# The float32 path of a matmul kernel as a short loop of one-tile steps

### What does this kernel compute?

```python
entities = jnp.einsum('be,le->bl', entity_idxs, W)
s = jnp.sum(entity_idxs, axis=1)
s_safe = jnp.where(s != 0, s, 1.0)
scale = jnp.where(s != 0, 1.0 / s_safe, 1.0)
return entities * scale[:, None]
```

### What does the change do?

The float32 path loads one tile at a time and multiplies it by the 8 groups. PE's part is three copies of an 8-matmul step and a loop around a fourth (head tile 0, head tile 1, the loop, the last tile): 32 matmuls in the program in place of 272. SP's part takes the head first, then a loop over the blocks with 8 steps of two transfers each: 21 transfers in place of 13. One semaphore takes the place of two. No line ahead of the branches at L199, L397 and L452 changes apart from the semaphore's declaration, and DVE's part of the path does not change.

```diff
--- before.py
+++ after.py
@@ -131,7 +131,7 @@
         low_summed = sem("low_summed")
         path_known = sem("path_known")
 
-        full_in = [sem(f"full_in_{s}") for s in range(SLOTS)]
+        full_in = sem("full_in")
         full_used = sem("full_used")
         full_bank = sem("full_bank")
         full_step = sem("full_step")
@@ -197,20 +197,18 @@
 
             sp.wait_ge(path_known, 1)
             with sp.If(sp.value_load(inexact[0:1, 0:1], min_val=0, max_val=1) != 0):
-                def load_full(n, s):
-                    sp.dma_start(w_full[:, s, :, 0:L], w_blocks[n]).then_inc(full_in[s], 16)
-                    sp.dma_start(x_sb[:, s, :, :], x_blocks[n]).then_inc(full_in[s], 16)
-
-                load_full(0, 0)
-                load_full(1, 1)
-                with sp.Fori(1, BLOCKS // 2) as i:
-                    for s in range(SLOTS):
-                        sp.wait_ge(full_used, 2 * i + s - 1)
-                        load_full(2 * i + s, s)
-                sp.wait_ge(full_used, BLOCKS - 1)
+                def load_full(x, w, rows=P):
+                    sp.dma_start(w_full[0:rows, 0, 0, 0:L], w).then_inc(full_in, 16)
+                    sp.dma_start(x_sb[0:rows, 0, 0, :], x).then_inc(full_in, 16)
+
                 for k, (row, rows) in enumerate(head):
-                    sp.dma_start(w_full[0:rows, 0, k, 0:L], w_t[row:row + rows, :]).then_inc(full_in[0], 16)
-                    sp.dma_start(x_sb[0:rows, 0, k, :], x_t[row:row + rows, :]).then_inc(full_in[0], 16)
+                    if k:
+                        sp.wait_ge(full_used, k)
+                    load_full(x_t[row:row + rows, :], w_t[row:row + rows, :], rows)
+                with sp.Fori(0, BLOCKS) as n:
+                    for j in range(T):
+                        sp.wait_ge(full_used, T * n + j + HEAD)
+                        load_full(x_blocks[n, :, j, :], w_blocks[n, :, j, :])
                 sp.wait_ge(y_out, 16 * PIECES)
                 sp.wait_ge(full_ready, BANKS)
                 sp.dma_start(out.rearrange("(b p) l -> p b l", p=P), y[:, :, :]).then_inc(full_out, 16)
@@ -450,27 +448,23 @@
                              stop=True).then_inc(low_summed, 1)
             pe.wait_ge(path_known, 1)
             with pe.If(pe.value_load(inexact[0:1, 0:1], min_val=0, max_val=1) != 0):
-                def product_full(s, j, rows, b, first, last):
-                    return nc.tensor.matmul(acc[:, b, 0:L + 1], x_sb[0:rows, s, j, b * P:(b + 1) * P],
-                                            w_full[0:rows, s, j, :], start=first, stop=last)
-
-                def multiply_full(s, landed, first):
-                    pe.wait_ge(full_in[s], landed)
-                    for j in range(T):
-                        for b in range(BANKS):
-                            mm = product_full(s, j, P, b, first and j == 0, False)
-                    mm.then_inc(full_used, 1)
-
-                multiply_full(0, 32, True)
-                multiply_full(1, 32, False)
-                with pe.Fori(1, BLOCKS // 2) as i:
-                    for s in range(SLOTS):
-                        multiply_full(s, 32 * i + 32, False)
-                pe.wait_ge(full_in[0], 32 * (BLOCKS // 2) + 32 * HEAD)
-                for b in range(BANKS):
-                    for k, (row, rows) in enumerate(head):
-                        mm = product_full(0, k, rows, b, False, k == HEAD - 1)
-                    mm.then_inc(full_bank, 1)
+                def multiply_full(rows=P, first=False, last=False):
+                    for b in range(BANKS):
+                        mm = nc.tensor.matmul(acc[:, b, 0:L + 1], x_sb[0:rows, 0, 0, b * P:(b + 1) * P],
+                                              w_full[0:rows, 0, 0, :], start=first, stop=last)
+                        if last:
+                            mm.then_inc(full_bank, 1)
+                    if not last:
+                        mm.then_inc(full_used, 1)
+
+                for k, (row, rows) in enumerate(head):
+                    pe.wait_ge(full_in, 32 * k + 32)
+                    multiply_full(rows, first=k == 0)
+                with pe.Fori(HEAD, HEAD + BLOCKS * T - 1) as k:
+                    pe.wait_ge(full_in, 32 * k + 32)
+                    multiply_full()
+                pe.wait_ge(full_in, 32 * (HEAD + BLOCKS * T))
+                multiply_full(last=True)
 
 
 def kernel(r_entity_idxs, L0_rec_W):
```

### What did one profiled run look like?

One profiled execution on the slowest core, in us unless ns is written; L12 is line 12 of the kernel. 1 busy time (PEld: TensorE's weight loads), 2 busy tenths in 40 slices (PEclk: granted clock), 3 DMA queues, 4 the chain that ended last, 5 costly groups with the idle time before them and its releaser, 6 DMA issues.

```text
span 154.0 us, 2291 instructions
## 1 busy us (share of the span) xinstructions
PE 133.4 (87%) x785; PEld 76.6 (50%) x785; DVE 90.6 (59%) x93; ACT 80.3 (52%) x103; POOL 0.5 (0%) x8
## 2 busy tenths in 40 slices
PE   0198999989989989989989989989989989999900
PEld 0043656545545545546545545545545545545500
DVE  0443975838538528628727826835845746648950
ACT  3462755464474464465456447437527527556720
POOL 1000000000000000000000000000000000000000
PEclk9999999999999999999999999999999999999985
DMA  5999999999999999999999999999999999999220
GB/s 165 320 417 423 412 429 421 412 422 419 421 421 417 422 422 417 426 419 419 421 421 419 421 419 418 424 417 419 426 417 413 432 417 406 349 348 346 90 61 4
DMA packets 13866, 58.20 MB, mean 378 GB/s; under 512 B 1148, under 2 KB 6480, under 8 KB 8228
## 3 DMA queue, kind: packets, MB, share of 16 engines
q1 hardware_dynamic: 13860, 58.13, 94.2%
HBM read 57.60 MB, written 0.52 MB: 377 GB/s over the span
## 4 chain that ended last, share of the span: by engine, by line
DMA 61%; PE 12%; issue 7%; DVE 6%; ACT 5%; SPq 4%; ACTq 0%; DVEq 0%
DMA x_sb<-x_t 61%; PE acc L414 12%; DVE w_parts L308 4%; ACT w_parts L230 3%; ACT act_out L236 1%; SPq L152 1%; SPq L156 1%; DVE w_rest L301 1%; ACT w_parts L224 1%; SPq L170 1%; SPq L190 0%; DVE y_sum L354 0%; SPq L161 0%; SPq L166 0%; DVE low_max L313 0%
## 5 line engine op out<-in xcount | busy, mean ns | idle before, releaser
L414 PE MATMUL acc<-w_parts,x_sb 128*128 128x385 bf16 (+1 forms) x784 | 133.2, 331 | 13.1 <-DVE w_parts L308 7.8
L414 PEld LDWEIGHTS acc<-w_parts,x_sb 128*128 128x128 bf16 (+1 forms) x784 | 76.6, 99 | 69.4 <-issue 16.1
L236 ACT ACTIVATE act_out<-x_sb 128x2048 bf16<-128x2048 uint16 (+4 forms) x31 | 48.0, 1549 | 42.5 <-DMA x_sb<-x_t 42.5
L313 DVE TENSOR_REDUCE low_max<-x_sb 128x2048 uint16 (+4 forms) x31 | 56.5, 1831 | 1.6 <-DMA x_sb<-x_t 1.6
L301 DVE TENSOR_TENSOR w_rest<-w_raw,w_parts 128x1024 f32<-128x1024 f32 (+2 forms) x14 | 15.2, 1091 | 37.8 <-ACT w_parts L224 37.8
L308 DVE TENSOR_TENSOR w_parts<-w_rest,w_parts 128x1024 bf16<-128x1024 f32 (+2 forms) x14 | 15.2, 1093 | 16.0 <-ACT w_parts L230 16.0
L224 ACT ACTIVATE w_parts<-w_raw 128x1024 bf16<-128x1024 bf16 (+2 forms) x14 | 13.3, 955 | 18.4 <-PE acc L414 12.7
L230 ACT ACTIVATE w_parts<-w_rest 128x1024 bf16<-128x1024 bf16 (+2 forms) x14 | 13.1, 943 | 1.9 <-DVE w_rest L301 1.9
L236 ACT ACTIVATION_READ_ACCUMULATOR act_out<-x_sb (+2 forms) x31 | 5.8, 187 | 0.0
L354 DVE TENSOR_TENSOR y_sum<-acc,y_sum 128x128 f32<-128x128 f32 x16 | 4.4, 280 | 0.8 <-ACT y_sum L269 0.7
L269 ACT ACTIVATE y_sum<-acc 128x128 f32<-128x128 f32 x8 | 2.2, 275 | 3.0 <-PE acc L414 2.9
(11 more groups left out here) (7 smaller groups left out, 0.8 us busy)
## 6 DMA issues: line engine op xcount, KB each, us to landing
x_sb<-x_t SPq DMA_DIRECT2D x46, 1024.0 KB, 16.5
w_raw<-w_t SPq DMA_DIRECT2D x12, 512.0 KB, 12.9
x_sb<-x_t SPq DMA_DIRECT2D x3, 512.0 KB, 9.4
x_sb<-x_t SPq DMA_DIRECT2D x4, 256.0 KB, 7.8
out<-y SPq DMA_DIRECT2D x4, 128.0 KB, 2.2
x_sb<-x_t SPq DMA_DIRECT2D x1, 336.0 KB
w_raw<-w_t SPq DMA_DIRECT2D x1, 64.0 KB
w_raw<-w_t SPq DMA_DIRECT2D x1, 42.0 KB
```

Source lines behind the costliest of these rows:

```text
L236: nc.scalar.activation(act_out[0:rows, buf, 0:tiles * n].rearrange("p (j b) -> p j b", j=tiles), low, ACT.Copy, accum_out=low_max[0:rows, ...
L313: nc.vector.tensor_reduce(low_max[0:rows, bass.ds(col, 1)], low, AX.XY, ALU.max).then_inc(dve_checked, count)
L414: return nc.tensor.matmul(acc[:, b, 0:N], x_top[0:rows, s, j, b * P:(b + 1) * P], w_parts[0:rows, s, j, :], start=first, stop=last)
```

### What were the times without the change?

| what | value |
|---|---|
| median of 3 runs | 155.78 us (155.61 to 155.93) |
| span of the profiled execution, first to last instruction | 154.0 us |
| median less span | 1.75 us |
| PE matmuls | 133.4 us busy, 785 |
| DVE | 90.6 us busy |
| ACT | 80.3 us busy |
| DMA | 58.20 MB, mean 378 GB/s |
| instruction queue q8 | 3 packets within the span, 0.05 MB |

### Faster or slower?

Run time went down by 2.2%.

The changed kernel takes 152.39 us (median of 4 runs, 152.21 to 152.70), the kernel before 155.86 us in the runs beside it: a ratio of 0.9778, 95% interval 0.9762 to 0.9793. 152.2 us were forecast, in a range of 151.7 to 152.8. The profiled execution has a span of 150.4 us and a time of 152.21 us.

The account below looks back on a forecast made before the run. The prediction took the end to wait for PE's 3776 ns branch into code not on hand; at 208 ns it saves 3.57 us, so 155.78 - 3.57 gives 152.2 us, range 151.7 to 152.8 us.

Parts of the forecast that it names:

- The end waits for PE's branch alone: Behind the last computing instruction: PE's flag branch takes 3776 ns, held until its target code has come; the barrier waits.
- The target is on hand after the change: PE's branch: the shorter body puts its target inside the 16 KB page that came at 139.2 us, so no hold.
- The price of a branch to code on hand: PE's branch after the change: 208 ns, taken from PE's own loop branch, saving 3568 ns.
- What is late next: End of kernel: all three drains fall together near 150.2 us; the last store lands 0.2 us ahead of need.
- The rest costs nothing: SP's longer body, the dropped semaphore and the order: costed at nothing, SP's part bounded by PE's 3.7 us for a miss.
- The sum: Whole kernel: span 154.0 - 3.57 = 150.5 us; with the same 1.75 us around it, 152.2 us.
- No gain: Rival: the gain fails to come, through PE or SP; chance 0.05 (0.03 for PE, 0.02 for SP).
- Slower: Rival: SP is held at two jumps in a row, 2 x 3.74 us, giving 159.7 us; chance 0.02.
- The store becomes the end: Rival: the last store takes 4.6 us to land and holds the end, about 154.6 us; chance 0.03.
- more than that: Rival: part of the 1.75 us around the span, a possible page wait, goes too, down to 150.5 us; chance 0.02.

Follow-up runs that it names:

- the kernel with the 85 tiny ones: Changed kernel with 104 float32 matmuls in PE's jumped-over body, plus 85 one-column matmuls at the start of PE's program: 152.59 us.
- the one kernel made for it: Changed kernel with SP's body of 101 transfers and 40 more waits at its end, meant to put a cut between SP's two targets: 154.82 us.
- SP with 3 and 4 blocks: Changed kernel with SP's loop taking 3 or 4 blocks in a pass (53 or 69 transfers in the body): 152.91 and 152.80 us, single runs.

### Why was the prediction right?

- *The end waits for PE's branch alone.* Right: it is the one line that changed, and the span fell with it, from 154.0 to 150.4 us.
- *The target is on hand after the change.* Right. It rests on the size of the float32 code, which no run shows, since none of these matmuls runs. In its place the runs showed two steps: with 32 of them no packet follows PE's branch, with 88 and 96 one does, and with 104 it comes in the branch and PE is held. If each step is the edge of a page as long as a packet, 16 KB, a whole page lies within 104 - 32 = 72 matmuls. That makes at least 228 B each, their share of the waits included: an estimate from these runs, with which the author's 22 KB for 88 and 26 KB for 104 in the expectations agree. By it the code on hand reaches at least 42 x 125 B + 96 x 228 B = 27 KB past the second packet's place, more than the one page of 16 KB that the prediction gives it. The 125 B for a bf16 matmul are good to a tenth: the three packets of the kernel with the 85 tiny ones are 120 matmuls apart, 137 B for each. That q8 brings the next page ahead of need was right; that its packet might be the page just being entered was too careful, by the same estimate. The 32 matmuls are read as leaving the target in the page in which PE already stands, since no packet follows the branch, as one does after 88 and 96.
- *The price of a branch to code on hand: 208 ns, from PE's own loop branch.* Measured 208 ns. That it fits to the nanosecond is in part luck: with one more packet behind the branch (88 and 96 matmuls, and 104 with the 85 ahead) it takes 344 to 449 ns, for which no row of before had a price.
- *What is late next.* SP, DVE and PE drain within 0.1 us of each other at 150.2 us, as worked out. PE's drain is shorter than was taken, 8 ns for 73, which changes nothing because SP's is the last. The store landed 1.8 us after its issue again, and its cover of 0.2 us held.
- *The rest costs nothing.* Right for the semaphore and the order: with them and 272 matmuls the time is that of before. Right for SP's body: 69 transfers are still without a hold (0.48 us from the end of SP's branch to its last wait), 101 are held 2.3 us. How many bytes of code a transfer has, no run shows.
- *The sum.* 3.57 us of span were worked out, 3.6 us measured; the median came 0.2 us higher than forecast, since the time stands 1.8 to 1.9 us above the span in these runs and not 1.75, and the spans of the four runs go from 150.4 to 150.9 us.
- *The rivals.* "No gain", which has a chance of 0.03 for PE and 0.02 for SP, exists for PE from 104 matmuls on. On SP the price of a missed target was wrong: 3.7 us was taken from PE, and SP's hold is 2.3 us, so a hold on SP gives 155.15 us, still a little less than before. "Slower" was not reached by the one kernel made for it, so its 159.7 us stands on no run. "The store becomes the end" and "more than that" did not come: the 1.8 to 1.9 us around the span stayed, although the q8 packet behind the span is gone.

### What carries over to other kernels?

Code that is jumped over can cost time, here 3.6 us of span: look at the stretch behind the last computing instruction, and there at the durations of the branches and at the gaps behind them on each engine. Make a body that is rarely run small enough for its end to be on hand, by loops in place of copies: here up to 96 float32 matmuls on PE and 69 transfers on SP were free of a hold, 104 and 101 were not. Which engine's body is too long the trace tells by the long branch (3316 to 3776 ns on PE) or gap (2.5 to 2.6 us on SP), with a packet of an instruction queue in it. Below that edge a still shorter body, 32 matmuls for 88, gained 0.14 us of PE's branch in the profile and nothing clear in the medians, and a change of length ahead of the branch moves the edge, as the 85 matmuls did: with them 104 are without a hold.

### What did the runs show of the hardware?

- A branch that is read as going into the next page, which is on hand, costs more than one read as staying within the page: on PE 344 to 449 ns for 208, on SP 0.48 us for 0.14 in the gap behind the branch. In each of the five kernels with such a branch (88, 96, 104 with the 85 ahead; SP with 3 and 4 blocks) one more packet follows, 1.1 to 1.7 us after the branch began; in the changed kernel none does. The loop's jump back crosses a page as well, as an estimate from the earlier trace rows (the first packet came 100 matmuls on, in the loop's first pass); no q8 packet comes between 26.8 and 139.2 us, and it costs 208 to 222 ns. So the extra time goes with the request for a page; that the request is what takes it is argued, not shown.
- A missed target held PE's branch for 3316, 3336, 3496 and 3776 ns in four profiles (104, 272, 272 with SP's 101 transfers, before). Its packet came 0.94 to 0.95 us after the branch began in the three shorter ones and 1.4 us after it in the longest, and the branch ended 2.4 to 2.6 us after the packet's start. Why the packet came later in the longest one, the kernel before, is not known.
- PE's hold is in the duration of its branch, SP's in the gap behind it: a list of long instructions alone would have shown the one and hidden the other.
